# Int8 fake quantization of two weight matrices: the scaling steps moved from ScalarE to VectorE

### What does this kernel compute?

```
def fake_quant_weight(w, bits=8):
    qmax = 2.0 ** (bits - 1) - 1
    scale = jnp.max(jnp.abs(w)) / qmax
    wq = jnp.clip(jnp.round(w / scale), -qmax - 1, qmax) * scale
    return w + stop_gradient(wq - w)

def qat_lora_linear(x, W, b, A, B):
    base = x @ fake_quant_weight(W).T + b
    return base + 2.0 * ((x @ A.T) @ B.T)

# x: (16, 2048, 1024), 16 heads of 64
p = softplus(q k^T / 8) ** 2, causal;  attn = p / (sum(p) + 1e-9)
x = layernorm(x + (attn @ v) @ w_proj.T + b_proj)
h = gelu(qat_lora_linear(x, W_fc (4096x1024), b_fc, A_fc, B_fc))
x = layernorm(x + qat_lora_linear(h, W_proj (1024x4096), b_proj, A_proj, B_proj))
```

### What does the change do?

Both scalings of a half go from ScalarE (`activation` with `Identity`) to VectorE (`tensor_scalar`), with the same per-partition scale and bias operands. Nothing of ScalarE is left in a half. The waits follow: what waited for ScalarE's counter `sAC` waits for VectorE's counter `sDV`, and waits that VectorE's own order already covers are gone. The order of halves, the buffers, the loads and the feed-forward stage stay.

```diff
-                vz = kb.op("scalar", lambda E, wslot=wslot, z0=z0, sc=sc: E.activation(
+                vz = kb.op("vector", lambda E, wslot=wslot, z0=z0, sc=sc: E.tensor_scalar(
                     b_d[:, z0:z0 + QN], b_ws[:, wslot * QN:(wslot + 1) * QN],
-                    AF.Identity, scale=g_scl[:, sc + 1:sc + 2]),
-                    waits=wq, inc=sAC)
-                ws_free2[wslot] = (sAC, vz)
+                    g_scl[:, sc + 1:sc + 2], None, ALU.mult),
+                    waits=wq, inc=sDV)
+                ws_free2[wslot] = (sDV, vz)
                 kb.op("vector", lambda E, z0=z0: E.tensor_copy(
-                    b_zi[:, z0:z0 + QN], b_d[:, z0:z0 + QN]),
-                    waits=[(sAC, vz)])
+                    b_zi[:, z0:z0 + QN], b_d[:, z0:z0 + QN]))
                 kb.op("vector", lambda E, z0=z0: E.tensor_copy(
-                    b_r[:, z0:z0 + QN], b_zi[:, z0:z0 + QN]),
-                    waits=[(sAC, qst["rfin"][p])])
+                    b_r[:, z0:z0 + QN], b_zi[:, z0:z0 + QN]))
...
-                vfin = kb.op("scalar", lambda E, dst=dst, z0=z0, sc=sc: E.activation(
-                    dst, b_r[:, z0:z0 + QN], AF.Identity,
-                    scale=g_scl[:, sc + 2:sc + 3],
-                    bias=g_scl[:, sc + 3:sc + 4]),
-                    waits=[(sDV, vstt2)], inc=sAC)
+                vfin = kb.op("vector", lambda E, dst=dst, z0=z0, sc=sc: E.tensor_scalar(
+                    dst, b_r[:, z0:z0 + QN], g_scl[:, sc + 2:sc + 3],
+                    g_scl[:, sc + 3:sc + 4], ALU.mult, ALU.add), inc=sDV)
...
                         wfc = [(sAC, stB["psF_free"][pp]), (sDV, u_ready),
-                               (sAC, qfc_gate[f // CC])]
+                               (sDV, qfc_gate[f // CC])]
...
-                        wpj = [(sAC, gelu_done[f]), (sAC, wp_gate[f])]
+                        wpj = [(sAC, gelu_done[f]), (sDV, wp_gate[f])]
```

### What did one profiled run look like?

How to read it: one execution, slowest core, us unless ns; L and a number is a source line. 1 busy time by engine, 2 the same in 40 slices (tenths; PEclk the granted TensorE clock), 3 DMA queues, 4 the chain that set the end, 5 groups by cost and what they waited for, 6 DMA issues and landing times. The chain is left out here.

```text
span 6064.0 us, 51609 instructions; the slowest of 8 cores (6050.0 to 6064.0 us)
## 1 busy us (share of the span) xinstructions
PE 3184.2 (53%) x12182; PEld 1090.7 (18%) x12354; DVE 1929.9 (32%) x3328; ACT 1999.8 (33%) x2465; POOL 160.2 (3%) x134
## 2 busy tenths in 40 slices
PE   0454555646665545555466500000187878878786
PEld 0120111001012101110110100000043433434343
DVE  2234333333333343333333345555401011110101
ACT  0013454636750235546367501222211111111111
POOL 0000000000000000000000000000000000000000
PEclk9875555555557755555555555555588988889888
DMA  3210001010001110010100053111100000000000
GB/s 85 75 39 30 29 15 39 7 39 12 6 13 56 40 32 26 19 35 7 46 5 6 12 173 106 50 49 50 44 15 28 15 15 29 15 28 15 28 15 14
DMA packets 91384, 205.95 MB, mean 34 GB/s; under 512 B 16823, under 2 KB 17080, under 8 KB 91100
## 3 DMA queue, kind: packets, MB, share of 16 engines
q1 hardware_dynamic: 81820, 169.09, 8.9%
q0 software_dynamic: 9280, 33.56, 1.4%
HBM read 168.79 MB, written 33.82 MB: 33 GB/s over the span
## 5 line engine op out<-in xcount | busy, mean ns | idle before, releaser
L497 ACT ACTIVATE a_tE<-psA 128x1024 f32<-128x1024 f32 x640 | 655.4, 1024 | 792.2 <-PE psA L489 768.3
L505 DVE TENSOR_TENSOR a_p<-a_ph 128x1024 bf16<-128x1024 bf16 x640 | 443.2, 692 | 1214.9 <-ACT a_ph L502 1109.9
L502 ACT ACTIVATE a_ph<-a_tE 128x1024 bf16<-128x1024 f32 x640 | 676.0, 1056 | 61.8 <-ACT a_tE L497 2.8
L489 PE MATMUL psA<-a_Q,a_K 64*128 64x512 bf16 x1280 | 651.5, 611 | 9.3 <-DVE a_Q L455 9.3
L533 PE MATMUL psU<-a_p,a_V 128*65 128x512 bf16 x640 | 330.8, 620 | 482.6 <-DVE a_p L505 268.1
L533 PE MATMUL psO<-a_p,a_V 128*65 128x512 bf16 x640 | 330.1, 619 | 468.5 <-DVE a_p L505 263.6
L934 PE MATMUL psA<-b_Wp,b_h 128*128 128x512 bf16 x1920 | 519.3, 391 | 23.1 <-issue 23.1
L922 PE MATMUL psA<-g_bprow,g_onesb 1*128 1x512 bf16 x64 | 29.8, 615 | 806.6 <-ACT b_h L906 806.6
L958 DVE TENSOR_SCALAR b_u<-psU 16x256 bf16<-16x256 f32 x16 | 6.6, 412 | 1261.8 <-PE psU L942 1261.8
L890 PE MATMUL psO<-b_X1T,b_Wfc 128*128 128x256 bf16 x2048 | 293.7, 291 | 97.6 <-ACT b_Wfc L768 84.5
L387 PE MATMUL psA<-a_xT,a_wqkv 128*128 128x512 bf16 x503 | 127.7, 418 | 327.4 <-DVE a_xT L291 326.8
(11 more groups left out here) (91 smaller groups left out, 2938.0 us busy)
## 6 DMA issues: line engine op xcount, KB each, us to landing
g_wstg<-xT SPq DMA_DIRECT2D x128, 256.0 KB
a_xf<-x SPq DMA_DIRECT2D x32, 512.0 KB
g_bc<-recb SPq DMA_DIRECT2D x128, 128.0 KB
x1scr<-g_xo POOLq DMA_DIRECT2D x32, 512.0 KB, 4.6
b_ws<-wfcT SPq DMA_DIRECT2D x32, 512.0 KB
b_ws<-wpF SPq DMA_DIRECT2D x32, 512.0 KB
b_x1f<-x1scr SPq DMA_DIRECT2D x32, 512.0 KB
b_ws<-wfcT SPq DMA_DIRECT2D x64, 256.0 KB
```

The source lines that it names most:

```text
L489: kb.op("tensor", lambda E, r2=r2, kc=kc, pb=pb, kchunk=kchunk, pp=pp: E.matmul(psA[:, (2 * pp + r2) * 512:(2 * pp + r2 + 1) * 512], a_K[p ...
L497: ve = kb.op("scalar", lambda E, pp=pp: E.activation(a_tE[:, :], psA[:, pp * 1024:(pp + 1) * 1024], AF.Exp, scale=0.125), waits=[(sPE, sco ...
L502: vl = kb.op("scalar", lambda E: E.activation(a_ph[:, :], a_tE[:, :], AF.Ln, bias=1.0), waits=[(sDV, st.get("ph_sq", 0))], inc=sAC)
L505: vsq = kb.op("vector", lambda E, pp=pp: E.tensor_tensor(a_p2[:, pp * 1024:(pp + 1) * 1024], a_ph[:, :], a_ph[:, :], ALU.mult), waits=[(sA ...
```

### How fast was the old version?

| | |
|---|---|
| median of 3 runs | 6067.91 us (6066.78 to 6081.5) |
| profiled execution, its own time | 6065.73 us |
| its span, slowest core | 6064.0 us (cores 6050.0 to 6064.0) |
| mean granted TensorE clock | 0.660 to 0.662 on every core |
| busy: PE / VectorE / ScalarE | 3184.2 / 1929.9 / 1999.8 us (53% / 32% / 33%) |
| VectorE instructions, ScalarE instructions | 3328, 2465 |

### What was predicted before the run?

Quantization alone, a serial chain across VectorE and ScalarE, was taken to bound the kernel from about 3702 to 4378 us. 6068 - 82 (shorter halves) - 76 (tile 0 overlapped) = 5910 us, range 5885 to 5942.

### Faster or slower?

Faster: a run takes 2.3% less time than it did.

The changed kernel took 5925.69 us (median of 10 runs, 5917.98 to 5971.58), the kernel before 6074.61 us (median of 10, runs beside those of the change included). The ratio is 0.9766, with a 95% interval of 0.9743 to 0.9788: 2.3% faster. The profiled execution took 5921.42 us with a span of 5919.7 us on its slowest core, at a mean granted TensorE clock of 0.663 to 0.665. The predicted 5910 us was 16 us low, inside its range.

What follows compares the result with a forecast made beforehand.

Steps and rivals of the forecast that it cites:

- That two engines took turns: Quantization: one serial chain across VectorE and ScalarE; a half takes 5.30 us, VectorE idle for 1.95 us of it.
- That the first tile would be hidden, for 76 us: Tile 0's gelus run inside the quantization; it ends some 3 us behind the last half instead of 79.
- TensorE would keep up even at half its clock: Last 40 halves release a second-product block every 9.2 us; tile 0's blocks took 2.5 us each.
- That VectorE would not slow down: Slower case, VectorE slowed by other engines' work: half 6.75 us, about 6180 us; chance of over 0.3% slower 0.02.
- the length of a half: Quantization half: 5.30 us loses 1.95, gains two VectorE operations with gaps, 1.2; about 4.62, saving about 82 us.

### Why was the prediction right?

**The main cause.** The kernel before ran each of 128 halves of the quantization as one round trip between two engines: VectorE's five operations, then ScalarE's second scaling (0.81 us), then ScalarE's first scaling of the next half (0.72 us). VectorE was idle for 1.95 us while these two ran. All gelus of the first feed-forward tile stood behind that work in ScalarE's order. Moving both scalings to VectorE took away the round trip and the queue in front of the gelus: the quantization went from 679.5 to 606.9 us, and the first tile ended 2.5 us behind it instead of 78.8. Together these shorten the profiled stretch by 148.9 us, and the kernel took 5925.69 us instead of 6074.61, a ratio of 0.9766 (0.9743 to 0.9788).

**That two engines took turns: right.** With both scalings left on ScalarE and only their order swapped, so that the next half's first scaling stood ahead of this half's second, the half fell from 5.30 to 3.45 us and the kernel to 5850.16 us (0.962, 0.9564 to 0.9676). So the lost time was not ScalarE's slower arithmetic but the place of its instructions. The Trainium skill says, in "PSUM — Partial Sum Buffer", section "Engine vs sequencer instructions", that the queues of ScalarE, VectorE and GpSimdE are strict FIFO (first in, first out). The trace agrees: in the kernel before, the first scaling of a half began 0.09 us behind the second scaling of the half ahead of it (4102.99 us against 4102.09 + 0.81), although it uses nothing of that scaling's result. It is no test of the queue alone, since the kernel's own counter makes each ScalarE instruction wait for the one before it.

**That the first tile would be hidden, for 76 us: right.** The measured gain of this part is 76.3 us (78.8 less 2.5). With the first gelu made to wait for the end of the quantization, and all else as in the changed kernel, the stretch from the quantization's start to the end of the first tile grew by 76.8 us. That kernel took 6013.21 us, 87.5 more than the changed one; its four runs spread from 6001.84 to 6053.9 us. The prediction said that TensorE would keep up even at half its clock, and it did: between 3780 and 4310 us it was granted 0.55 of full speed, so it ran mostly at the lower of its two clock levels. The four products of the last block took 1.87 us, in a stretch granted 0.50 (4290 to 4309 us), and 1.04 us in one granted 1.00 (4499 to 4512 us). All of a block's work on TensorE took about 4.3 us at the lower level (4290.73 to 4295.05 us), and the weights of a block arrived every 9.4 us.

**That VectorE would not slow down: right.** The quantization took 606.9 us with the first tile inside it and 606.5 us with the tile held back.

**The step that was mis-sized: the length of a half.** The prediction put a half at 4.62 us and the saving of the shorter halves at 82 us. Measured were 4.70 us for an undisturbed half and 72.6 us in all. The two new operations took 0.49 and 0.55 us, close to the 0.46 and 0.55 assumed. What was left out is a gap: a half of seven operations has seven gaps of 0.10 us. The prediction kept what was left of the old half (5.30 less the 1.95 idle, 3.35) and added two gaps, but the idle time that vanished had also stood for one. Its terms add up to 3.35 + 1.01 + 0.20 = 4.56 us. It wrote 4.62 without a reason for the other 0.06, which by luck made up for over half of the missing gap. The durations 2.93 + 0.49 + 0.55 and 0.73 of gaps make 4.70.

The other 6 us are 16 stops of VectorE, 0.46 us instead of 0.10, one in every eight halves and always ahead of the conversion back from integer. They stand in the changed kernel and equally where the first tile was held back, so they do not come from the first tile's work on TensorE and ScalarE; what they come from is open. Together: 679.5 / 128 = 5.31 us for a half before, (5.31 - 4.70) x 128 = 78 us, less 6 us is 72 us.

**The rest.** The median came out 16 us above the forecast of 5910 us. The forecast took 158 us (82 + 76) off 6068 us, the median of three runs of the kernel before; over ten runs that median is 6074.61 us, 7 us higher, and the saving between the medians is 149 us, 9 us smaller. The 9 us match the mis-sized half (82 less 72.6). Differences of a few us are no larger than what the stages ahead of the quantization, the same in all these kernels, move by themselves: the quantization began at 3698.9 us in the profiled execution of the kernel before, at 3702.5 in that of the changed one and at 3734.7 in that of the kernel with the order swapped.

**What the change gave away.** Moving only the first scaling shortened the quantization to 520.5 us, against 606.9 with both moved, because ScalarE's 0.81 us then ran beside VectorE. The second move lengthened VectorE's half by 0.65 us, 86 us in all, and freed ScalarE for the first tile's gelus, which gave back about 75 us. So the two kernels end together: 5931.53 us and 5925.69 us. Keeping both scalings on ScalarE in the swapped order was better than either, by about 75 us, though its first tile was not hidden (78.1 us behind the last half).

### What carries over to other kernels?

Where two in-order engines hand a chain of tiles back and forth, read the idle time ahead of the first operation of a tile. Compare it with the other engine's operations that lie in it. Here 1.95 us were the end of one tile (0.81 us), the start of the next (0.72 us) and the hand-offs around them. In such a case try swapping the order of these two first. Here that was worth 3.8%, and moving the same work to the other engine 2.3%.

And look at what stands behind such a phase in an engine's order. TensorE waited 590 us for a gelu because of the gelu's place alone; since the weights arrive block by block, freeing it was worth 76 us, not 590.

### What did the runs show of the hardware?

- A `tensor_scalar` on VectorE with per-partition operands took longer than a plain conversion of the same size: 0.427 us for 512 elements without one, 0.486 to 0.489 with one, 0.546 with two. At 1024 elements it is 0.813 with two against 0.694 without. So it is about 0.06 us for each such operand at either size. Each operand here comes with one more arithmetic step; a step with a constant added nothing that shows (`scalar_tensor_tensor` 0.692 us, `tensor_tensor` 0.693), but no run separates the two for `tensor_scalar`.
- The plain conversion takes 0.427 us at 512 elements (float to int32, and back) and 0.694 at 1024 (float to bfloat16). If the types make no difference, that is 0.267 for 512 elements and 0.160 that do not depend on the size. The Trainium skill names such a fixed term for VectorE in "VectorE: DVE Perf Modes", section "The TRN2 errata — SBUF-src ops pay a fixed extra latency per instruction"; it puts the measured one at about 150 cycles, an estimate of 0.156 us at its 0.96 GHz. The trace agrees with 0.160.
- With VectorE never waiting for another engine, its stream shows stops of 0.46 us: 16 with seven operations a half (37.9 us apart, always ahead of the same line), 6 with six (35 to 104 us apart, each ahead of another line), none with five. None show in the kernel before, apart from its waits for ScalarE. No run here isolates their cause.
